# Three one-hot slots, h one tile ahead of the counts, and the bias entered once, in the counting stage of a GNN kernel

**Trace summary.** The page is one execution under the profiler, slowest core; times in us unless marked ns, Lnnn a source line. Parts: engine busy times, 40 slices in busy tenths (PEclk is TensorE's granted clock), DMA queues, the critical chain, the costliest instruction groups (busy, mean ns, idle before and its releaser), DMA issues. The chain is left out here.

```text
span 1509.7 us, 18794 instructions
## 1 busy us (share of the span) xinstructions
PE 1096.2 (73%) x5288; PEld 754.5 (50%) x5292; DVE 950.1 (63%) x1829; ACT 607.4 (40%) x835; POOL 581.9 (39%) x493
## 2 busy tenths in 40 slices
PE   3788768952478788778607899968999876816586
PEld 1343356741467777667303477858454421205473
DVE  6466576448345566565595689994277777464355
ACT  0322343230233343443111477767046767731231
POOL 0000044403668784000330576765066667601102
PEclk9999979965678899998758899979899988865697
DMA  2000000032488999998512111110211011001795
GB/s 87 0 0 1 0 1 0 0 122 79 151 262 276 304 299 295 298 305 280 169 40 72 42 43 29 54 32 15 72 42 43 28 49 42 14 1 36 260 322 185
DMA packets 118761, 164.20 MB, mean 109 GB/s; under 512 B 26357, under 2 KB 68925, under 8 KB 118698
## 3 DMA queue, kind: packets, MB, share of 16 engines
q1 hardware_dynamic: 101722, 124.37, 26.3%
q0 software_dynamic: 5600, 18.35, 3.8%
q10 hardware_dynamic: 11376, 20.71, 3.7%
HBM read 133.59 MB, written 29.82 MB: 108 GB/s over the span
## 5 line engine op out<-in xcount | busy, mean ns | idle before, releaser
L1339 POOL TENSOR_TENSOR am<-CT,qb 128x1024 f32<-128x1024 f32 x128 | 300.6, 2362 | 193.2 <-DMA qb<-q_scratch 110.3
L1438 DVE TENSOR_TENSOR am<-PS,am 128x1024 f32<-128x1024 f32 x128 | 156.6, 1223 | 53.3 <-ACT PS L1350 48.6
L1350 ACT ACTIVATE PS<-adb,ab 128x1024 f32<-128x1024 f32 x128 | 143.0, 1117 | 103.2 <-DVE am L1438 102.7
L973 PE MATMUL PS<-xgT,w1r 128*128 128x128 f32 x1264 | 179.1, 303 | 2.6 <-DMA w2r<-in_L_ffn_W 2.6
L973 PEld LDWEIGHTS PS<-xgT,w1r 128*128 128x128 f32 x1264 | 172.2, 219 | 4.1 <-DMA w2r<-in_L_ffn_W 3.4
L1422 DVE CUSTOM_DVE_ANT_0 masked<-PS,mask 128x1024 f32<-128x1024 f32 x128 | 156.1, 1220 | 27.8 <-issue 26.1
L1547 PE MATMUL PS<-PT,h 128*65 128x512 f32 x256 | 136.0, 679 | 37.3 <-ACT PT L1357 19.8
L1357 ACT ACTIVATE PT<-am,as 128x1024 f32<-128x1024 f32 x128 | 145.1, 1134 | 0.7 <-DVE am L1438 0.6
L1536 PEld LDWEIGHTS PS<-h,PT 128*128 128x128 f32 x1024 | 127.9, 206 | 11.3 <-ACT PT L1357 7.5
L1055 DVE TENSOR_TENSOR w2l<-w2r,w2h 128x1024 fp32r<-128x1024 f32 x79 | 105.6, 1337 | 43.5 <-ACT w2h L1023 42.4
L1536 PE MATMUL PS<-h,PT 128*128 128x129 f32 x1024 | 128.6, 289 | 5.5 <-ACT PT L1357 5.5
(11 more groups left out here) (288 smaller groups left out, 1852.4 us busy)
## 6 DMA issues: line engine op xcount, KB each, us to landing
w1r<-in_L_ffn_W SPq DMA_DIRECT2D x79, 512.0 KB, 5.3
w2r<-in_L_ffn_W SPq DMA_DIRECT2D x79, 512.0 KB, 6.9
ys_scratch<-yo ACTq DMA_DIRECT2D x79, 256.0 KB, 4.9
xg<-xs_scratch SPq DMA_DIRECT2D x71, 128.0 KB, 4.6
adb<-a_scratch SPq DMA_DIRECT2D x16, 512.0 KB, 3.7
qb<-q_scratch SPq DMA_DIRECT2D x16, 512.0 KB, 4.1
wc<-in_L_gnn_W POOLq DMA_DIRECT2D x16, 256.0 KB, 5.7
xg<-xs_scratch SPq DMA_DIRECT2D x15, 256.0 KB, 5.1
```

What stands on the lines that cost most here:

```text
L973: mm = pe.matmul(PS[:, 2 + j % 2, c * P:(c + 1) * P], w1r[:, j, k, c * P:(c + 1) * P], xgT[:, j % 2, k, :], start=(k == 0), stop=(k == KD ...
L1339: pool.tensor_tensor(am[:, k % RING, :], CT[:, s, :], qb[:, hd % 2, :], ALU.add).then_inc(s_sum, 1)
L1350: act.activation(RELU, adb[:, hd % 2, :], ACT.Relu, bias=ab[:, s, hd:hd + 1]).then_inc(s_relu, 1)
L1438: dve.tensor_tensor(am[:, k % RING, :], RELU, am[:, k % RING, :], ALU.add).then_inc(s_all, 1)
```

**Old kernel.**

| what | before |
|---|---|
| time, median of 3 | 1501.57 us |
| profiled execution, span | 1511.43 us, 1509.7 us |
| counts of tile 0 begin | 24.57 us |
| counts of tile 1, 2, 5, 7 begin | 52.73, 71.05, 128.17, 164.74 us |
| closing matmul of tile 7's counts begins | 176.26 us |
| last sign of the turned C written | 185.21 us |
| last row sum read, reciprocal done | 200.05 us |
| granted clock 20-38, 38-56, 56-170, 170-190, 190-210 us | 1.00, 0.81, 1.00, 0.90, 0.59 |
| TensorE busy 56-74 us, VectorE busy 56-74 us | 15.50, 11.78 of 18 us |

**Task.**

```python
h = layernorm(x) @ W + b
adj = jnp.zeros((N, N)); adj = adj.at[row, col].set(1.0); adj = adj.at[col, row].set(1.0)
adj = adj + jnp.eye(N)
adj = adj / jnp.maximum(adj.sum(axis=1, keepdims=True), 1.0)
out = diffusion_weights[0] * h
cur = h
for i in range(STEPS):
    cur = adj @ cur
    out = out + diffusion_weights[i + 1] * cur
x = x + relu(out)
```

**Change tried.** The one-hot buffers get a third slot, and both engines count the slots modulo three. VectorE computes the scales of the layer norm before the first one-hot, and TensorE turns tiles 0 and 1 of x and computes h of tile 0 before the first counts; behind the counts of tile t come turned C of t - 1, turned x of t + 2 and h of t + 1. The bias is no longer added to h: since each row of the scaled adjacency sums to one, the bias times the sum of the diffusion weights is added once, in VectorE's first pass over the accumulator. The matmul with zeros that closes a tile's counts has 2 columns in place of 512. The two small additions of the diagonal move from VectorE to GpSimd, and the mask of the last tile comes after its turned C.

```diff
-        oh_src = place("oh_src", [P, 2, EC, N], BF16, 176 * KIB)
+        HOT = 3
+        oh_src = place("oh_src", [P, HOT, EC, N], BF16, 176 * KIB)
...
+                for i in range(NT):
+                    own = slice(i * P, (i + 1) * P)
+                    pool.wait_ge(s_raw, i + 1)
+                    pool.tensor_tensor(both[:, i % 2, own], both[:, i % 2, own], ident[:], ALU.add).then_inc(s_both, 1)
+                    link(pool.tensor_tensor(CT[:, i, own], CT[:, i, own], ident[:], ALU.add))
+                own_edge(NT - 1)
...
+                dve.wait_ge(s_in_w, 48)
+                dve.tensor_reduce(wsum[:], wdiff[:], X, ALU.add)
+                dve.wait_ge(s_sqrt, 1)
+                link(dve.reciprocal(tq[:], sq[:]))
...
+                dve.tensor_scalar(b0[:], b0[:], wsum[:], None, ALU.mult)
...
-                        slot = within(dve.snap(u % 2), 0, 1)
+                        slot = within(dve.snap(u % HOT), 0, HOT - 1)
...
-                    if t == 0:
-                        scales()
-                    else:
-                        remainder(t - 1)
-                remainder(NT - 1)
+                    remainder(t)
...
-                    link(dve.scalar_tensor_tensor(both[:, i % 2, :], C[:, i, :], 1.0, sgn[:, i, :], ALU.min, ALU.max))
-                    dve.tensor_tensor(both[:, i % 2, own], both[:, i % 2, own], ident[:],
-                                      ALU.add).then_inc(s_both, 1)
-                    dve.tensor_tensor(CT[:, i, own], CT[:, i, own], ident[:], ALU.add)
+                    dve.scalar_tensor_tensor(both[:, i % 2, :], C[:, i, :], 1.0, sgn[:, i, :], ALU.min, ALU.max
+                                             ).then_inc(s_raw, 1)
...
+                normed(0)
+                normed(1)
+                turned_x(0)
+                turned_x(1)
+                for t in range(2, NT):
+                    normed(t)
+                higher(0)
                 for t in range(NT):
                     act.wait_ge(s_tile, t + 1)
                     act.copy(C[:, t, :], ...).then_inc(s_C, 1)
+                    if t + 1 < NT:
+                        masked_out(t)
+                    if t:
                         turned_C(t - 1)
+                    if t + 2 < NT:
+                        turned_x(t + 2)
                     if t + 1 < NT:
+                        higher(t + 1)
                 turned_C(NT - 1)
+                masked_out(NT - 1)
...
-                pe.sem_inc(s_free, 2)
+                pe.sem_inc(s_free, HOT)
...
-                    pe.matmul(PS[:, 5, :], ones1[:], b0[:], start=False, stop=True).then_inc(s_h0, 1)
+                    mm.then_inc(s_h0, 1)
+
+                turn_x(0)
+                turn_x(1)
+                first_h(0)
...
-                        mm = pe.matmul(PS[:, 2 * (t % 2) + h, :], onesb[:], zerob[:], start=False, stop=True)
+                        mm = pe.matmul(PS[:, 2 * (t % 2) + h, 0:2], onesb[:], zerob[:, 0:2], start=False, stop=True)
                     mm.then_inc(s_tile, 1)
-                    if t == 0:
-                        turn_x(0)
-                    else:
+                    if t:
                         turn_C(t - 1)
+                    if t + 2 < NT:
+                        turn_x(t + 2)
                     if t + 1 < NT:
-                        turn_x(t + 1)
-                    first_h(t)
+                        first_h(t + 1)
...
-                            link(dve.tensor_scalar(acc[:, t, :], hi_x[:, t, :].bitcast(F32), wdiff[:, 0:1], None,
-                                                   ALU.mult))
+                            link(dve.scalar_tensor_tensor(acc[:, t, :], hi_x[:, t, :].bitcast(F32), wdiff[:, 0:1], b0[:],
+                                                          ALU.mult, ALU.add))
```

More of the change, by code:

```diff
@@ L183, in build @@
         adj = place("adj", [P, NT, N], F32R, 144 * KIB)
-        oh_src = place("oh_src", [P, 2, EC, N], BF16, 176 * KIB)
[L185 to L188, removed]
+        HOT = 3
+        oh_src = place("oh_src", [P, HOT, EC, N], BF16, 176 * KIB)
+        oh_dst = place("oh_dst", [P, HOT, EC, P], BF16, 202 * KIB)
+        eT = place("eT", [P, 2, EC, EQ], F32, 110 * KIB)
+        W0 = place("W0", [P, KD, D], F32, 102 * KIB)
+        b0 = place("b0", [P, D], F32, 200 * KIB)
+        wsum = place("wsum", [P, 1], F32, 206 * KIB + 704)
         nmr = place("nmr", [P, NT], F32, 206 * KIB + 640)
@@ L217, in build @@
         s_xt, s_xtm, s_h0, s_hi0, s_lo0 = (sem("h0_" + k) for k in ("turned", "moved", "sum", "hi", "lo"))
-        s_mask, s_sgn = sem("mask_ready"), sem("signs_ready")
+        s_mask, s_sgn, s_raw = sem("mask_ready"), sem("signs_ready"), sem("both_without_diagonal")
         with nc.Block() as block:
@@ L225, in _ @@
                 sp.dma_start(W0[:], ins["L0_gnn_W"].rearrange("(k p) n -> p k n", p=P)).then_inc(s_in_w, 16)
-                sp.dma_start(b0[:], ins["L0_gnn_b"].rearrange("(o n) -> o n", o=1)).then_inc(s_in_w, 16)
+                sp.dma_start(b0[:], bcast(ins["L0_gnn_b"], D)).then_inc(s_in_w, 16)
                 sp.dma_start(wdiff[:], bcast(ins["L0_gnn_diffusion_weights"], STEPS + 1)).then_inc(s_in_w, 16)
@@ L253, in _, with own_edge @@
                 pool.partition_all_reduce(reachm[:], reach[:], EQ, RMAX).then_inc(s_reachm, 1)
-                for t in range(NT):
+                def own_edge(t):
                     own = slice(t * P, (t + 1) * P)
@@ L259, in _ @@
                                             channel_multiplier=-1))
+                for t in range(NT - 1):
+                    own_edge(t)
+                for i in range(NT):
[4 more added lines that the diff above has]
+                own_edge(NT - 1)
             @block.vector
@@ L309, in _ @@
                 dve.wait_ge(s_range, 1)
[L311 to L318, removed]
+                dve.wait_ge(s_in_w, 48)
+                dve.tensor_reduce(wsum[:], wdiff[:], X, ALU.add)
+                dve.wait_ge(s_sqrt, 1)
+                link(dve.reciprocal(tq[:], sq[:]))
+                link(dve.tensor_tensor(tq[:], tq[:], ve[:], ALU.mult))
+                link(dve.tensor_tensor(tq[:], tq[:], sq[:], ALU.add))
+                link(dve.tensor_scalar(tq[:], tq[:], 0.5, None, ALU.mult))
+                link(dve.reciprocal(rs[:], tq[:]))
+                dve.scalar_tensor_tensor(nmr[:], mv[:, :, 0], -1.0, rs[:], ALU.mult, ALU.mult).then_inc(s_rs, 1)
+                dve.tensor_scalar(b0[:], b0[:], wsum[:], None, ALU.mult)
                 def remainder(t):
@@ L340, in _ @@
                         ins_.then_inc(s_hot, 1)
-                    if t == 0:
-                        scales()
-                    else:
-                        remainder(t - 1)
-                remainder(NT - 1)
+                    remainder(t)
                 dve.wait_ge(s_sgn, NT)
                 for i in range(NT):
-                    own = slice(i * P, (i + 1) * P)
                     if i >= 2:
                         dve.wait_ge(s_adj, i - 1)
-                    link(dve.scalar_tensor_tensor(both[:, i % 2, :], C[:, i, :], 1.0, sgn[:, i, :], ALU.min, ALU.max))
-                    dve.tensor_tensor(both[:, i % 2, own], both[:, i % 2, own], ident[:],
-                                      ALU.add).then_inc(s_both, 1)
-                    dve.tensor_tensor(CT[:, i, own], CT[:, i, own], ident[:], ALU.add)
+                    dve.scalar_tensor_tensor(both[:, i % 2, :], C[:, i, :], 1.0, sgn[:, i, :], ALU.min, ALU.max
+                                             ).then_inc(s_raw, 1)
                 dve.wait_ge(s_adj, NT)
@@ L374, in _, with normed, higher, masked_out @@
                 act.wait_ge(s_rs, 1)
-                for t in range(NT):
+                def normed(t):
                     act.activation(xln[:, t, :], x[:, t, :], ACT.Identity, bias=nmr[:, t:t + 1],
                                    scale=rs[:, t:t + 1]).then_inc(s_norm, 1)
+                def higher(t):
+                    act.wait_ge(s_h0, t + 1)
+                    act.copy(hi_x[:, t, :], PS[:, 5, :]).then_inc(s_hi0, 1)
+                def masked_out(t):
+                    act.activation(mask[:, t, :], PS[:, 2 * (t % 2):2 * (t % 2) + 2, :].rearrange("p a n -> p (a n)"),
+                                   ACT.Relu, bias=far[:], scale=NEG).then_inc(s_mask, 1)
+                normed(0)
[5 more added lines that the diff above has]
+                higher(0)
                 for t in range(NT):
@@ L381, in _ @@
                              ).then_inc(s_C, 1)
-                    act.activation(mask[:, t, :], PS[:, 2 * (t % 2):2 * (t % 2) + 2, :].rearrange("p a n -> p (a n)"),
-                                   ACT.Relu, bias=far[:], scale=NEG).then_inc(s_mask, 1)
-                    if t == 0:
-                        turned_x(0)
-                    else:
+                    if t + 1 < NT:
+                        masked_out(t)
+                    if t:
                         turned_C(t - 1)
```

(17 more changed lines are left out.)

**After the run.** Change in run time: -2.7%.

The changed kernel takes 1456.06 us (median of 4 runs, 1450.32 to 1466.11) against 1497.73 us for the kernel before on the same chips (1492.67 to 1505.25): a ratio of 0.9729, with a 95% interval from 0.969 to 0.9767, or 41.7 us less. The profiled execution took 1454.56 us.

A forecast was written before the change was run, and what follows sets the result against it. The prediction took TensorE to set the pace in the first stage, up to about 200 us, waiting for VectorE. Gains of 25.6 + 8.5 + 2.3 less 1.5 made 35 us, with 1467 us predicted, range 1455 to 1480.

The forecast's parts named there:

- TensorE sets the pace and waits for VectorE with two slots: First stage, count matmuls: TensorE waits for VectorE's third group until a slot is freed; three slots give back up to 2.4 us a tile.
- The two matmuls lie on the path: TensorE's period in the first stage: dropping the bias matmuls saves 1.1 us, shrinking the closing zero matmul 0.4 us.
- The period: First stage, one tile's repeat on TensorE: 18.3 us becomes 14.5; six periods and the last tile's counts gain 25.6 us.
- The start: Before tile 1's counts: norm first, tile 0's counts begin 5 us later, tile 1's at about 44.2, not 52.73; 8.5 us gained.
- The tail: End of the first stage: h of tile 7 no longer between counts and turned C; 8.9 us become 6.6, 2.3 us gained.
- The eight sums keep their 1.66 us step: Adjacency sums: step stays 1.66 us, VectorE's saving coming back as a hop over GpSimd and the two buffers.
- The diffusion: The diffusion's first step gets dearer on VectorE, 0.26 us a tile; 1 to 2 us lost.
- The clock as the way to the other side: Denser TensorE work lowers the granted clock; at 0.59 a period would be 24.6 us and the time 1545 us.

**Why the prediction was right, and where a step missed.**

The forecast was 1467 us in a range from 1455 to 1480; the changed kernel takes 1456.06 us, near the lower end of it. The main cause of the 41.7 us is the third one-hot slot: put alone into the kernel before, it ends the counting stage 20.7 us sooner and gives a ratio of 0.9863, and taken out of the changed kernel it costs the stage 22.5 us. That is over half of the 39.1 us that the stage gained. The two matmuls taken off TensorE (the bias matmul and the long closing matmul) are worth 14.2 us when put back, and the new order of scales, turned x and h 8.2 us. The diagonal on GpSimd costs 1.9 us. Taken out one at a time these are 22.5 + 14.2 + 8.2 - 1.9 = 43.0 us, a little above the 39.1 us. Most of the excess stands at the start: the runs with two slots and with both matmuls put back begin their first turned x 0.4 and 0.7 us later than the changed kernel, and their first h takes 5.28 and 5.53 us in place of 4.53.

**TensorE sets the pace and waits for VectorE with two slots: right.** The forecast read five groups of 1.81 us inside 11.5 us of counts and put the difference, 2.4 us a tile, down to slots that came free too late: VectorE could begin the third group only when TensorE had used up the first. With three slots TensorE's idle time ahead of all counts is 0.9 us in place of 22.5, and the five groups take 9.02 us. With two slots in the changed kernel, waits of 1.28, 0.35 and 0.78 us a tile return. The engine rates did not change: a one-hot of the sources takes 480 ns after and 481 before. What changes is when a group can be begun. In the trace of the changed kernel with two slots, TensorE takes up the third group 3.08 us after it has used up the first (1.81 us into the counts): 2.24 us of VectorE's work and 0.84 us of handing over. It wants it after one more group, 1.81 us; the difference is the wait of 1.28 us. With three slots the fourth group has two groups' time, 3.62 us, and is there at 1.81 + 3.08 = 4.89 us (4.6 was forecast), wanted at 5.43; the fifth is there at 7.13, wanted at 7.24; a sixth, which one tile has, would be there at 9.37 and is wanted at 9.05 us, and that tile does show a wait, of 0.34 us, the only one in the counts of the changed kernel.

**The two matmuls lie on the path: right.** 1.1 + 0.4 = 1.5 us a period was forecast; with both put back the period went from 14.12 to 15.62 us.

**The period: 14.5 us forecast, 14.12 measured, the wait mis-sized.** Over six periods and the last counts the forecast gave 25.6 us, the traces 28.1. The forecast set five groups at 9.05 us against the 11.53 from the first count matmul to the closing one, and rounded the difference down to 2.4, and the gain of the period from 3.9 to 3.8. But the next group begins a little before the last matmul of a group is over, and without waits the same stretch is 8.86 us. So the waits cost 2.67 us a tile: with two slots in the changed kernel the period is 16.79 us, 2.67 us longer, and the kernel before shortens by 18.3 - 15.62 = 2.7 us with a third slot. With 1.5 us for the two matmuls that is 18.3 - 4.2 = 14.1 us.

**The start: 8.5 us forecast, 10.5 measured, and the reason was too narrow.** The forecast had tile 0's counts begin 5 us later and tile 1's at 44.2 us; they began 4.4 us later and at 42.2. Between the two lie 13.26 us and not a full period, since no C is turned behind tile 0, and tile 0's counts ran as one piece of 9.02 us; only h of tile 0 was slow (4.53 us, later ones 3.60). The forecast also put the whole gain down to the norm coming first. With the old order put back into the changed kernel, tile 1's counts begin 6.6 us later, not 10.5. With the third slot alone in the kernel before they begin 2.0 us sooner. The other 1.9 us were not taken apart; the bias matmul (1.1 us) and the shorter closing matmul (0.4 us) stood in this stretch too.

**The tail: 2.3 us forecast, 2.7 measured.** The forecast had it all from h of the last tile no longer standing between its counts and the last turned C: 8.98 us from the closing matmul to the first sum became 6.32. With the old order put back alone it is 7.44 us, so the order gives 1.1 us of it. The other 1.5 us is what the bias matmul and the longer closing matmul took in this stretch before (1.1 + 0.4).

**"The eight sums keep their 1.66 us step": the step that failed.** The eight sums that build the adjacency went from 14.8 to 17.0 us, a loss of 2.2 us. The forecast let VectorE's saving come back as a hop over GpSimd and the two buffers, and kept the step. But the addition on GpSimd takes 1.29 us where it falls beside VectorE's next sum and 0.45 us where it does not, and VectorE's sums then come in pairs, 3.89 us for two. ScalarE's pass over the tile waits for the long addition, and VectorE's third sum waits for ScalarE to free the buffer. With the additions back on VectorE the eight sums took 14.8 us again. The Trainium skill, page "SBUF — State Buffer", section "SBUF: two separate sides", says that VectorE, in an operation with two SBUF inputs, and GpSimd take a shared pair of ports as an exclusive lock for the whole instruction, and that whichever starts first holds it. The trace agrees: the long addition starts while VectorE's second sum runs and ends 0.3 us after it, not before. No run here separates this lock from another reason for which GpSimd would wait on VectorE.

**The diffusion: 1 to 2 us of loss forecast, none measured.** The operation that enters the bias now takes 0.99 us a tile in the mean, 0.72 before, so the added 0.27 us is as forecast. But the diffusion took 105.0 us against 105.7 before. Between 161 and 181 us TensorE is busy 19.52 us and VectorE 12.65 us of 20, so the dearer operation falls into VectorE's slack. The runs show nothing for this term.

**The clock as the way to the other side: did not come.** The forecast named 1545 us if denser TensorE work brought the granted clock down to the 0.59 seen where TensorE idled. With TensorE busy 17.94 of 18 us, the granted clock between 56 and 74 us is 1.00, the upper level of 2.4 GHz. The low clock stands where TensorE does little: 0.60 between 137.6 and 161 us, with 2.21 us of work. That way was built on a row that shows the opposite: between 190 and 210 us of the kernel before TensorE is busy 9.42 of 20 us, and it had stood idle for 17.4 us until 200.6. At the start the denser work even gave some time back: with the wait of 6.4 us ahead of tile 1 the granted clock was 0.81 and h took 5.22 us, without it 1.00 and 3.60, so by an estimate from these two rows some 1.6 of the 10.5 us gained there are clock. The Trainium skill, page "TensorE: Matmul & The Clock Gate", section "What's actually happening", says that "the default state is throttled, and activity releases the throttle". By that rule denser work keeps the clock high, and this trace agrees.

The sum: 25.6 + 8.5 + 2.3 - 1.5 = 35 us forecast; 28.1 + 10.5 + 2.7 - 2.2 = 39.1 us in the stage and 0.7 in the diffusion measured, 41.7 us by the medians. The three gains were set too small. The two losses are not the same one: the forecast's 1.5 us were to come from the diffusion and did not come, and the 2.2 us came in the eight sums, where nothing was set down.

**What to carry to other kernels.**

Where a fast consumer takes several pieces in a row and all slots are full when it begins, a freed slot comes back filled only after the producer's time for a piece and the hand-overs (2.24 + 0.84 = 3.08 us here), and the consumer has (slots - 1) pieces of work until then (1.81 us with two slots, 3.62 with three); compare these two, not the mean loads of the engines. VectorE was busy 11.78 of 18 us and TensorE 15.50, and yet TensorE waited for VectorE. An operation moved from VectorE to GpSimd can take longer beside VectorE's next operation than alone, and VectorE can wait for it by way of a third engine, as here (1.29 us against 0.45): price it beside that neighbour. Where several parts of a change act in one stretch, put them back one at a time: the gains at the start and at the tail each looked like the work of the new order alone, and it gave 6.6 of 10.5 and 1.1 of 2.7 us.

**What the runs showed of the hardware.**

The same addition of 128 x 128 on GpSimd took 0.45 us with VectorE idle and 1.29 us beside VectorE's sum with two SBUF inputs, a factor of 2.9. After a wait of 6.4 us, in a stretch with a granted clock of 0.81, the eight matmuls of h took 5.22 us, and 3.60 where it was 1.00. The eight matmuls of the first h took 4.53 to 5.53 us in the kernels that compute it ahead of the counts, although the granted clock shows as 1.00 there; no run shows why. Taking a slot number modulo three in place of two cost nothing that shows: VectorE's one-hots come every 0.56 us with two slots and with three. Executions of identical later stages differed by up to 17 us (1186.2 to 1203.4 us over one profiled execution of each of seven variants of this kernel), against 8 to 22 us for the single parts of the change, so a part of a change is better judged by the milestones of its stage than by the kernel's time.
